# Second-pass tile loads of a mixture-of-experts kernel: each waits for a counted number of hand-overs, in place of all 38

## The chip, the cores and the metric

The kernel runs on one core of a Trainium2 chip. The metric is the device time of one execution in microseconds; the time before is the median of three runs. One more execution was taken by the hardware profiler, and the trace and the page that are read here are of that one.

A core has five engines that run side by side and wait for each other through semaphores: TensorE (PE, matrix products; PEld is its weight load), VectorE (DVE), ScalarE (ACT), GpSimd (POOL) and SyncE (SP). SP and POOL issue the transfers (DMAs) that matter here.

## The reference

`x` holds 128 sequences of 32 tokens with 128 features: 4096 tokens. Each token is normalised (over features, then over its sequence), and scaled and shifted by a vector made from the sequence's subject. Then a router picks two of eight experts, and the token's result is x plus the two experts' outputs, weighted:

```python
h = h_norm * gamma[:, None, :] + beta[:, None, :]
h_flat = h.reshape(-1, D)
probs = jax.nn.softmax(h_flat @ router_w, axis=-1)
gates, idx = jax.lax.top_k(probs, TOPK)          # TOPK = 2
gates = gates / gates.sum(-1, keepdims=True)
combine = jnp.zeros((N, E)).at[jnp.arange(N)[:, None], idx].add(gates)
hid = jax.nn.relu(jnp.einsum('nd,edf->nef', h_flat, exp_w1) + exp_b1)   # FF = 512
eout = jnp.einsum('nef,efd->ned', hid, exp_w2) + exp_b2
y = jnp.einsum('ned,ne->nd', eout, combine)
return x + y.reshape(x.shape)
```

## The kernel before, in words

**Stages.** The tokens stand in 32 chunks of 128, and 8 chunks make a set (4 sets). For each set the kernel normalises, routes and computes for each token its lower expert (class A, experts 0 to 6) and its higher expert (class B, experts 1 to 7), and the place of its row in a table `rows` in device memory. The table has a region for each class and expert. A row carries the normalised token, x, both gates, both places and the token's number (261 floats). POOL's `send` (line 344) scatters each chunk's 128 rows to the class A regions.

Then two passes over tiles of 128 rows of one expert follow, with 38 tiles in each (`NA`, the most that the counts can need; unused ones load rows that are marked as nowhere). Tile i goes through these steps:

- SP's `load` (line 257) reads the tile's row number from `row_of` into a register (line 259), waits until the ring buffer is free (line 262: buffer i % 16 is free when tile i-16 has been stored), and loads 128 rows (line 263).
- PE transposes the tile (`turn_rows`, line 834), DVE copies it to SBUF (line 731) and copies the expert's first weights (line 708).
- PE makes the first product (line 842, 8 matmuls in the profile), ACT applies bias and relu (line 477), PE makes the second product (line 856), DVE adds the second bias (line 715), and multiplies by the gate and adds to x in the tile (line 720).
- POOL stores the tile. In pass 1 (`hand_on`, line 357) it scatters the rows to the class B regions of their tokens' higher experts, by a place that each row carries. In pass 2 (`give_back`, line 365) it scatters the finished x rows to the output. Each store adds 16 to the semaphore `returned` of its buffer when it lands.

PE works on three tiles at once: in step i of the loop at line 860 it transposes tile i, makes the first product of tile i-1 and the second of tile i-2. The loop is written once for each pass, so at the end of pass 1 the last products are made before tile 38 is transposed. DVE's loop at line 723 has the same form.

**Order on the queues.** SP takes its instructions in order: the loads of pass 1, in four parts as the sets' rows arrive (lines 267 to 273), then `fill(1)` (line 276), which stores seven blocks of 128 empty rows behind the last row of each class B region, then waits for the list of pass 2 and for the fills to land (lines 279, 280). Lines 281 and 282 then wait until all 38 hand-overs have landed, and only then come the loads of pass 2 (line 283). POOL sends all 32 chunks (`SENT_AHEAD` is 32, so the loop at line 376 is empty), then hands on 38 tiles, then gives back 38.

**The lists.** `list_first` (line 604) orders pass 1's tiles by set and, within a set, by expert. A set holds the full tiles that its tokens complete, and the last set also the tiles that remain part full; `seg_end` holds the running end of each set's and expert's tiles in rows, `seg` their lengths. `list_second` (line 632) orders pass 2's tiles by expert alone. It is made by DVE within pass 1, at tile 6 (`LIST_AT`, line 732); PE turns it round by two small matmuls (`list_turned`, line 800), and DVE writes it out as integers at tile 8 (`tiles_out`, line 648). `settle` lets the next DVE instruction wait for the one before; an instruction without it is followed at once.

A row of higher expert e comes from tiles of pass 1 whose lower expert is below e.

Of the kernel before, what the change touches and what calls it, by code (L numbers as in the profile page):

```python
# [16 lines left out]
E, FF = 8, 512  # L17
S, SE, SH, S2 = 32, 64, 128, 64
P = 128
FC = FF // P  # L20

CHUNKS = B * T // P
# [3 lines left out]
SETS = 4  # L26
# [17 lines left out]
NA = TILES_BY[-1]  # L44
NT = CLASSES * NA
ZEROS_AT = CLASSES * HALF
TABLE_ROWS = ZEROS_AT + (CE - 1) * P
SENT_AHEAD = 32
LIST_AT = 6
NOWHERE = 1 << 20  # L50
RING = 16
# [9 lines left out]
def conditional_moe_kernel(nc, x, ids, ln_g, ln_b, subj_emb, hyp_w1, hyp_b1, hyp_w2, hyp_b2,  # L61
# [5 lines left out]
    with ctx:  # L67
        def sb(name, shape, dt=fp32):
            return ctx.enter_context(nc.sbuf_tensor(name, shape, dt))

        def sem(name):
            return ctx.enter_context(nc.semaphore(name))
# [80 lines left out]
        jump_b = sb("jump_b", [P, E + 1])  # L153
        next_expert_b = sb("next_expert_b", [P, E])
        passed_b = sb("passed_b", [P, E])
        steps_by_b = sb("steps_by_b", [P, 2, E])
        whole_b = sb("whole_b", [P, E], i32)
        whole_b2 = sb("whole_b2", [P, E], i32)
        tile_no_b = sb("tile_no_b", [P, 2])
        fill_f = sb("fill_f", [1, CLASSES, E])  # L160
        row_of = sb("row_of", [1, NT], i32)
        bias_of = sb("bias_of", [1, NT], i32)
        expert_of = sb("expert_of", [1, NT], i32)
        fill_at = sb("fill_at", [1, CLASSES, E], i32)
        tile_in = sb("tile_in", [P, RING, ROW])
        hT = sb("hT", [P, 2, P])
# [13 lines left out]
        pPos = [ps[:, 7 - n % 2, 64:64 + KET] for n in range(SETS)]  # L180
        pTot = [ps[:, 7 - n % 2, 192:192 + CLASSES * E] for n in range(SETS)]
        pB1 = ps[:, 6, 208:208 + E * FC]
        pList = [ps[0:1, 6, 256:256 + 2 * NA], ps[0:1, 4 + LIST_AT % 2, 256:256 + 2 * NA]]

        pHid = [ps[:, 2 * n:2 * n + 2, 0:2 * P].rearrange("p b (c r) -> p b c r", r=P) for n in range(2)]
        pTile, pY = [ps[:, 4 + n, 0:P] for n in range(2)], [ps[:, 6 + n, 0:D] for n in range(2)]
# [19 lines left out]
        filled = sem("filled")  # L206
        loaded = [sem(f"loaded{n}") for n in range(RING)]
        returned = [sem(f"returned{n}") for n in range(RING)]
        tile_ps, tile_sb, hid_ps, hid_sb, y_ps, y_sum, y_sb = (
            sem(n) for n in ("tile_ps", "tile_sb", "hid_ps", "hid_sb", "y_ps", "y_sum", "y_sb"))  # L210
        weights_ready = sem("weights_ready")
# [5 lines left out]
        def uses(n, tiles):  # L217
            return 16 * len(range(n, tiles, RING))
# [5 lines left out]
        @block.sync  # L224
        def _(sp):
            for s in range(SETS):
                c = slice(s * SET, (s + 1) * SET)
                sp.dma_start(X[:, c, :], x_rows[:, c, :]).then_inc(x_in[s], 16)
                if s == 0:
                    sp.dma_start(b_hyp1[:, :], column(hyp_b1)).then_inc(bias_in, 16)  # L230
                    sp.dma_start(b_hyp2[:, :], column(hyp_b2)).then_inc(bias_in, 16)
                    sp.dma_start(b_sty1[:, :], column(sty_b1)).then_inc(bias_in, 16)
                    sp.dma_start(b_gam[:, :], column(sty_b2[0:D])).then_inc(bias_in, 16)
                    sp.dma_start(b_bet[:, :], column(sty_b2[D:2 * D])).then_inc(bias_in, 16)
                if s == 1:
                    sp.dma_start(w_router[:, :], router_w).then_inc(norm_in, 16)
                    sp.dma_start(g_col[:, :], column(ln_g)).then_inc(norm_in, 16)
                    sp.dma_start(b_col[:, :], column(ln_b)).then_inc(norm_in, 16)
            sp.dma_start(b1raw[:, :], exp_b1.rearrange("e (c p) -> (e c) p", p=P)).then_inc(b1_in, 16)
            sp.dma_start(W1[:, :].rearrange("d (e f) -> d e f", e=E), exp_w1.rearrange("e d f -> d e f")).then_inc(w1_in, 16)  # L240
            sp.dma_start(B2[:, :], exp_b2.rearrange("(a e) d -> a (e d)", a=1).to_broadcast([P, E * D])).then_inc(b2_in, 16)
            sp.dma_start(W2[:, :].rearrange("p (n d) -> p n d", d=D), exp_w2.rearrange("e (c p) d -> p (e c) d", p=P)).then_inc(w2_in, 16)


            sp.wait_ge(consts, 1)
            sp.dma_start(rows[ZEROS_AT:TABLE_ROWS, :].rearrange("(n p) w -> p n w", p=P),
                         filling[:, :].rearrange("p (a w) -> p a w", a=1).to_broadcast([P, CE - 1, ROW])).then_inc(filled, 16)


            def fill(m):  # L250
                sp.wait_ge(fill_ready, 1)
                for e in range(m, m + CE):
                    r = sp.value_load(fill_at[0:1, m, e:e + 1], min_val=0, max_val=TABLE_ROWS - P)
                    sp.dma_start(rows[bass.ds(r, P), :], filling[:, :]).then_inc(filled, 16)


            def load(i):
                k = i % RING
                r = sp.value_load(row_of[0:1, i:i + 1], min_val=0, max_val=TABLE_ROWS - P)  # L259
                if i >= RING:  # L260

                    sp.wait_ge(returned[k], uses(k, i))
                sp.dma_start(tile_in[:, k, :], rows[bass.ds(r, P), :]).then_inc(loaded[k], 16)


            sp.wait_ge(tiles_ready, 1)
            for p in range(SETS):
                for q in range(p * SQ, (p + 1) * SQ):
                    sp.wait_ge(sent[q], 16 * QUAD)
                if p == SETS - 1:  # L270
                    sp.wait_ge(filled, 16 * (CE + 1))
                for i in range(TILES_BY[p - 1] if p else 0, TILES_BY[p]):
                    load(i)
                if p == 1:
                    fill(0)
            fill(1)


            sp.wait_ge(tiles_ready, 2)
            sp.wait_ge(filled, 16 * (CLASSES * CE + 1))  # L280
            for n in range(RING):
                sp.wait_ge(returned[n], uses(n, NA))
            for i in range(NA, NT):
                load(i)
            for n in range(RING):
                sp.wait_ge(returned[n], uses(n, NT))

        @block.gpsimd
        def _(pool):
# [81 lines left out]
                                        bounds_check=last_token, oob_is_err=False).then_inc(returned[k], 16)  # L371


            for c in range(SENT_AHEAD):
                send(c)
            for c in range(SENT_AHEAD, CHUNKS):
                if (c - SENT_AHEAD) % 2 == 0:
                    hand_on((c - SENT_AHEAD) // 2)
                send(c)
            for i in range((CHUNKS - SENT_AHEAD + 1) // 2, NA):  # L380
                hand_on(i)
            for i in range(NA, NT):
                give_back(i)

# [100 lines left out]
        def _(dve):  # L485
# [146 lines left out]
            def list_second():  # L632
                settle(V.tensor_scalar(whole_b[:, :], come[:, 1, SETS, :], float(P - 1), None, ALU.add))
                settle(V.tensor_scalar(whole_b2[:, :], whole_b[:, :], P.bit_length() - 1, P.bit_length() - 1,
                                       ALU.logical_shift_right, ALU.logical_shift_left))
                settle(V.tensor_copy(seg_b[:, 0, :], whole_b2[:, :]))
                settle(V.tensor_tensor_scan(seg_end_b[:, 1:E + 1], ones[:, 0:E], seg_b[:, 0, :], 0.0, ALU.mult, ALU.add))
                V.tensor_scalar(jump_b[:, E:E + 1], seg_end_b[:, E:E + 1], -1.0, float(ZEROS_AT), ALU.mult, ALU.add)
                V.tensor_scalar(passed_b[:, :], seg_end_b[:, 1:E + 1], at[:, 0:1], None, ALU.is_le)
                settle(V.tensor_tensor(jump_b[:, 0:E], first[:, 1, 0, :], seg_end_b[:, 0:E], ALU.subtract))  # L640
                V.tensor_tensor(steps_by_b[:, 1, :], passed_b[:, :], next_expert_b[:, :], ALU.mult)
                settle(V.tensor_tensor(seg_b[:, 2, :], jump_b[:, 1:E + 1], jump_b[:, 0:E], ALU.subtract))
                settle(V.tensor_tensor(steps_by_b[:, 0, :], passed_b[:, :], seg_b[:, 2, :], ALU.mult))
                settle(V.tensor_reduce(tile_no_b[:, :], steps_by_b[:, :, :], AX.X, ALU.add))
                V.scalar_tensor_tensor(tile_no_b[:, 0:1], tile_no_b[:, 0:1], float(HALF - REGION), at[:, :], ALU.add, ALU.add).then_inc(list_ready, 1)


            def tiles_out(m):
                tiles = slice(m * NA, (m + 1) * NA)
                dve.wait_ge(list_ps, m + 1)  # L650
                row, expert = pList[m][:, 0:NA], pList[m][:, NA:2 * NA]
                V.tensor_scalar(bias_of[:, tiles], expert, float(FC), None, ALU.mult)
                V.tensor_scalar(expert_of[:, tiles], expert, float(FF), None, ALU.mult)
                V.tensor_copy(row_of[:, tiles], row).then_inc(tiles_ready, 1)
                dve.wait_ge(tiles_ready, m + 1)
# [86 lines left out]
        def _(pe):  # L742
# [57 lines left out]
            def list_turned(m):  # L800
                pe.wait_ge(list_ready, m + 1)
                no = tile_no_b if m else tile_no
                for a in range(2):
                    last = mm(pList[m][:, a * NA:(a + 1) * NA], no[:, a:a + 1], ident[:, 0:NA], start=True, stop=True)
                last.then_inc(list_ps, 1)

# [89 lines left out]
```

## Time and profile before

| | us |
|---|---|
| median of 3 runs | 268.46 |
| lowest and highest of them | 268.18, 270.17 |
| the profiled execution | 267.3 |
| its span, first to last instruction | 265.3 |
| PE busy | 196.0 |
| DVE busy | 148.9 |
| ACT busy | 125.9 |
| POOL busy | 111.4 |

Times in the trace are in microseconds from the span's start. A row of a timeline is one instruction, or several alike merged (x8), with its start and length; in brackets stands how long its engine was idle before it, and what ended that. The chain of work that ended last is followed back from the last instruction, at each step to what released it. PEclk is the clock that TensorE was granted, as a share of 2.4 GHz: 1.00 is 2.4 GHz and 0.50 is 1.2 GHz. Where rows are rounded to 0.01 us, sums can differ by as much.

### The profile page before, as it was taken

What the parts mean: (1) busy time and instruction counts of PE and PEld (TensorE: products, weight loads), DVE (VectorE), ACT (ScalarE), POOL (GpSimd) and SP (SyncE); (2) the same over time, 40 slices, a digit from 0 to 9 for tenths busy, and PEclk for the clock granted to TensorE, in tenths of its full rate; (3) what the DMA queues carried; (4) which work ended last, traced back from release to release, by engine and by line L of the source; (5) the groups of instructions that cost most, each with busy time, mean ns of one, the idle gap of its engine ahead of it and who ended that gap; (6) DMA issues with size and microseconds to landing.
All of it is one profiled execution on the core that took longest, in us unless ns stands there. A gap on an engine that the chain in (4) does not pass through costs nothing.

```text
span 265.3 us, 6651 instructions
## 1 busy us (share of the span) xinstructions
PE 196.0 (74%) x1505; PEld 189.4 (71%) x1505; DVE 148.9 (56%) x570; ACT 125.9 (47%) x375; POOL 111.4 (42%) x146
## 2 busy tenths in 40 slices
PE   0472918649163299999999999429999999999910
PEld 0262918548162199899999999419999999999910
DVE  0499678565855236765656566213656565656410
ACT  0586463656130045556565656205656565656500
POOL 7000037173652714445454545600554545454540
PEclk9996565757755569999999999957999999999995
DMA  5999003021120555566644521124553343311000
GB/s 156 281 385 348 18 25 108 32 93 71 60 101 20 149 160 174 162 176 202 198 147 131 184 86 46 49 62 123 146 153 102 103 113 102 97 33 37 30 6 0
DMA packets 26420, 30.96 MB, mean 117 GB/s; under 512 B 4931, under 2 KB 21638, under 8 KB 26385
## 3 DMA queue, kind: packets, MB, share of 16 engines
q1 hardware_dynamic: 21264, 19.68, 26.1%
q0 software_dynamic: 4576, 10.66, 11.5%
q8 instruction: 14, 0.23, 0.4%
q10 hardware_dynamic: 544, 0.22, 0.3%
q14 instruction: 22, 0.17, 0.3%
HBM read 17.22 MB, written 14.52 MB: 120 GB/s over the span
## 4 chain that ended last, share of the span: by engine, by line
PE 70%; DVE 15%; DMA 4%; issue 2%; ACT 2%; SPq 1%; POOL 1%; POOLq 0%; ACTq 0%; DVEq 0%
PE ps L842 27%; PE ps L856 26%; PE ps L779 5%; PE ps L834 3%; PE ps L769 3%; PE ps L787 2%; DVE hT_all L549 2%; DVE inst L534 2%; DMA tile_in<-rows 2%; DMA emb<-in_L_cond_subj_emb_dram 2%; DVE hT_all L552 1%; DVE Z L668 1%; DMA rows<-tile_in 1%; SPq L259 1%; PE ps L796 1%
## 5 line engine op out<-in xcount | busy, mean ns | idle before, releaser
L477 ACT ACTIVATE hid<-ps,B 128x128 f32<-128x128 f32 x304 | 87.4, 367 | 84.1 <-PE ps L842 83.9
L842 PE MATMUL ps<-hT,w_tile 128*128 128x128 f32 x608 | 84.4, 284 | 0.8 <-DVE hT L731 0.6
L856 PE MATMUL ps<-W,hid 128*128 x608 | 81.0, 276 | 0.6 <-ACT hid L477 0.6
L842 PEld LDWEIGHTS ps<-hT,w_tile 128*128 128x128 f32 x608 | 77.2, 199 | 1.7 <-issue 1.3
L856 PEld LDWEIGHTS ps<-W,hid 128*128 128x128 f32 x608 | 74.7, 193 | 1.0 <-issue 1.0
L368 POOL DMA_INDIRECT out_dram<-tile_in x38 | 37.3, 982 | 46.4 <-DVE tile_in L720 46.0
L350 POOL DMA_INDIRECT rows<-H x32 | 31.4, 982 | 56.4 <-DVE H L597 47.8
L360 POOL DMA_INDIRECT rows<-tile_in x38 | 37.6, 990 | 40.8 <-DVE tile_in L720 40.2
L715 DVE TENSOR_TENSOR y<-ps,B 128x128 f32<-128x128 f32 x76 | 22.2, 292 | 46.8 <-PE ps L856 46.8
L708 DVE COPY w_tile<-W 128x512 f32 x76 | 32.5, 427 | 15.9 <-issue 8.3
L779 PE MATMUL ps<-w_router,hT_all 128*128 128x8 f32 x64 | 14.2, 360 | 25.1 <-DVE hT_all L552 25.1
L779 PEld LDWEIGHTS ps<-w_router,hT_all 128*128 128x128 f32 x64 | 14.0, 330 | 25.6 <-issue 25.6
L834 PE MATMUL ps<-ident,tile_in 128*128 128x128 f32 x76 | 21.7, 286 | 13.4 <-DMA tile_in<-rows 13.4
L731 DVE COPY hT<-ps 128x128 f32<-128x128 f32 x76 | 21.6, 284 | 11.8 <-PE ps L834 11.8
L720 DVE SCALAR_TENSOR_TENSOR tile_in<-y,tile_in 128x128 f32<-128x128 f32 x76 | 26.0, 344 | 0.0
L834 PEld LDWEIGHTS ps<-ident,tile_in 128*128 128x128 f32 x76 | 11.2, 147 | 14.3 <-issue 12.1
L422 ACT ACTIVATE H<-ps 128x512 f32<-128x512 f32 x8 | 4.8, 599 | 21.5 <-PE ps L787 21.5
L769 PE MATMUL ps<-center,Z 128*128 128x128 f32 x64 | 12.8, 383 | 0.2 <-DVE Z L668 0.2
L769 PEld LDWEIGHTS ps<-center,Z 128*128 128x128 f32 x64 | 12.3, 295 | 0.5 <-issue 0.5
L403 ACT ACTIVATE Z<-H,st 128x128 f32<-128x128 f32 x24 | 9.6, 481 | 0.2
L787 PE MATMUL ps<-ident,hT_all 128*128 128x128 f32 x32 | 7.8, 425 | 0.0
L787 PEld LDWEIGHTS ps<-ident,hT_all 128*128 128x128 f32 x32 | 7.0, 247 | 0.0
(166 smaller groups left out, 119.8 us busy)
## 6 DMA issues: line engine op xcount, KB each, us to landing
tile_in<-rows SPq DMA_DIRECT2D x76, 130.5 KB, 2.2
H<-in_x_dram SPq DMA_DIRECT2D x4, 512.0 KB, 4.7
W<-in_L_cond_exp_w_dram SPq DMA_DIRECT2D x1, 2048.0 KB, 9.4
rows<-filling SPq DMA_DIRECT2D x14, 130.5 KB
rows<-filling SPq DMA_DIRECT2D x1, 783.0 KB
rows<-tile_in POOLq DMA_INDIRECT x38, 2.9
out_dram<-tile_in POOLq DMA_INDIRECT x38, 2.3
B<-in_L_cond_exp_b_dram SPq DMA_DIRECT2D x1, 512.0 KB, 11.1
```

The source lines that it names most:

```text
L350: pool.indirect_dma_start(out=rows[:, :], out_offset=bass.IndirectOffsetOnAxis(ap=H[:, c, GO_A:GO_A + 1].bitcast(i32), axis=0), in_=H[:, c ...
L360: pool.indirect_dma_start(out=rows[:, :], out_offset=bass.IndirectOffsetOnAxis(ap=tile_in[:, k, GO_B:GO_B + 1].bitcast(i32), axis=0), in_= ...
L368: pool.indirect_dma_start(out=token_rows, out_offset=bass.IndirectOffsetOnAxis(ap=tile_in[:, k, TOKEN:TOKEN + 1].bitcast(i32), axis=0), in ...
L477: last = act.activation(hid[:, i % 2, c, :], pHid[i % 2][:, c // 2, c % 2, :], ACT.Relu, bias=B1[:, bass.ds(b[i] + c, 1)])
L708: V.tensor_copy(w1_tile[:, k % 4, :], W1[:, bass.ds(w, FF)]).then_inc(weights_ready, 1)
L715: V.tensor_tensor(y[:, n % 4, :], pY[n % 2], B2[:, bass.ds(w[n] // FC, D)], ALU.add).then_inc(y_sum, 1)
L720: V.scalar_tensor_tensor(tile_in[:, k, D:2 * D], y[:, n % 4, :], tile_in[:, k, gate_at:gate_at + 1], tile_in[:, k, D:2 * D], ALU.mult, ALU ...
L769: last = mm(pZc[q % 4][:, a * P:(a + 1) * P], Z[:, QUAD * q + a, :], center[:, :], start=True, stop=True)
L779: last = mm(pLogit[s][:, (c - s * SET) * E:(c - s * SET + 1) * E], hT_all[:, c * P:(c + 1) * P], w_router[:, :], start=True, stop=True)
L834: nc.tensor.transpose(pTile[i % 2], tile_in[:, k, 0:D], ident[:, :]).then_inc(tile_ps, 1)
L842: last = mm(pHid[i % 2][:, c // 2, c % 2, :], w1_tile[:, i % 4, c * P:(c + 1) * P], hT[:, i % 2, :], start=True, stop=True)
L856: last = mm(pY[i % 2], hid[:, i % 2, c, :], W2[:, bass.ds(w + c * D, D)], start=(c == 0), stop=(c == FC - 1))
```

## The change

Pass 2's loads no longer stand behind 16 waits for all hand-overs. POOL counts landed hand-overs in order in a new semaphore `handed`: after it has issued hand-over i, it waits until hand-over i-3 (`LANDING`) has landed, and adds one. DVE's second list gets a third column: for each tile the end, in rows, of the last set's tiles of pass 1 through the expert below the tile's own; `tiles_out` divides it by 128, makes it at least 1 and writes it to `need_of`. A load of pass 2 reads this number into a second register and waits until `handed` has reached it. The loop of `send` and `hand_on` is rewritten; the order of POOL's transfers stays as it was.

```diff
...
-SENT_AHEAD = 32
+LANDING = 3
...
-        steps_by_b = sb("steps_by_b", [P, 2, E])
+        steps_by_b = sb("steps_by_b", [P, 3, E])
+        upto = sb("upto", [P, E])
...
-        tile_no_b = sb("tile_no_b", [P, 2])
+        tile_no_b = sb("tile_no_b", [P, 3])
...
+        need_of = sb("need_of", [1, NA], i32)
...
             def load(i):
                 k = i % RING
                 r = sp.value_load(row_of[0:1, i:i + 1], min_val=0, max_val=TABLE_ROWS - P)
+                if i >= NA:
+                    n = sp.value_load(need_of[0:1, i - NA:i - NA + 1], min_val=1, max_val=NA)
                 if i >= RING:
 
                     sp.wait_ge(returned[k], uses(k, i))
+                if i >= NA:
+                    sp.wait_ge(handed, n)
                 sp.dma_start(tile_in[:, k, :], rows[bass.ds(r, P), :]).then_inc(loaded[k], 16)
...
             sp.wait_ge(filled, 16 * (CLASSES * CE + 1))
-            for n in range(RING):
-                sp.wait_ge(returned[n], uses(n, NA))
             for i in range(NA, NT):
                 load(i)
...
-            for c in range(SENT_AHEAD):
+            def settled(i):
+                pool.wait_ge(returned[i % RING], uses(i % RING, i + 1))
+                pool.sem_inc(handed, 1)
+
+            for c in range(CHUNKS):
                 send(c)
-            for c in range(SENT_AHEAD, CHUNKS):
-                if (c - SENT_AHEAD) % 2 == 0:
-                    hand_on((c - SENT_AHEAD) // 2)
-                send(c)
-            for i in range((CHUNKS - SENT_AHEAD + 1) // 2, NA):
+            for i in range(NA):
                 hand_on(i)
+                if i >= LANDING:
+                    settled(i - LANDING)
+            for i in range(NA - LANDING, NA):
+                settled(i)
...
                 settle(V.tensor_tensor_scan(seg_end_b[:, 1:E + 1], ones[:, 0:E], seg_b[:, 0, :], 0.0, ALU.mult, ALU.add))
+                rest = (SETS - 1) * E
+                V.tensor_copy(upto[:, 1:E], seg[:, 0, rest + 1:rest + E])
+                V.tensor_copy(upto[:, 0:1], seg_end[:, rest + 1:rest + 2])
...
                 settle(V.tensor_tensor(seg_b[:, 2, :], jump_b[:, 1:E + 1], jump_b[:, 0:E], ALU.subtract))
+                V.tensor_tensor(steps_by_b[:, 2, :], passed_b[:, :], upto[:, :], ALU.mult)
...
                 row, expert = pList[m][:, 0:NA], pList[m][:, NA:2 * NA]
+                if m:
+                    V.tensor_scalar(need_of[:, :], pList[m][:, 2 * NA:3 * NA], 1.0 / P, 1.0, ALU.mult, ALU.max)
...
-                for a in range(2):
+                for a in range(3 if m else 2):
...
```

## Rows read from the trace of the kernel before

**Rows 1.** Page, part 2: TensorE and its granted clock in 40 slices of 6.63 us.

```profile
PE   0472918649163299999999999429999999999910
...
PEclk9996565757755569999999999957999999999995
```

**Rows 2.** Chain that ended last, a steady stretch of pass 1: start us, us, what.

```profile
122.97 0.89 PE ps L856 x8
123.86 0.11 PE ps L834
123.97 0.89 PE ps L842 x8
```

**Rows 3.** The same chain at the border of the passes.

```profile
168.07 1.17 PE ps L856 x8
...
169.88 0.36 DVE tile_in L720
...
171.52 2.09 DMA rows<-tile_in
...
174.75 0.35 SPq L263
...
175.15 0.27 SPq L259
...
175.87 2.01 DMA tile_in<-rows
```

**Rows 4.** Windows at the border: us, PE, PEld, DVE, ACT, POOL busy, PEclk, DMA, GB/s.

```profile
169.30:172.00 2.70, 0.00 (x0) 0.00 (x0) 0.81 (x3) 0.00 (x0) 1.88 (x3) 1.00 0.14 43
...
177.00:182.00 5.00, 4.42 (x20) 4.16 (x21) 2.06 (x6) 1.77 (x6) 0.00 (x0) 0.50 0.46 130
```

**Rows 5.** Timeline at the border: start us, us, engine, line, operation, count, [idle before].

```profile
176.99 0.45 PE L834 MATMUL ps<-ident,tile_in 128*128 128x128 f32 x1 [7.76 <-DMA tile_in<-rows]
177.47 0.29 DVE L731 COPY hT<-ps 128x128 f32<-128x128 f32 x1 [7.25 <-PE ps L834]
...
178.22 0.43 DVE L708 COPY w_tile<-W 128x512 f32 x1 [0.46 <-issue]
178.26 1.97 PE L842 MATMUL ps<-hT,w_tile 128*128 128x128 f32 x8
178.56 0.28 DVE L731 COPY hT<-ps 128x128 f32<-128x128 f32 x1
...
183.23 1.06 PE L842 MATMUL ps<-hT,w_tile 128*128 128x128 f32 x8
```

**Rows 6.** Timeline of pass 1, around the second list (tiles 1 to 8).

```profile
98.00 1.06 PE L842 MATMUL ps<-hT,w_tile 128*128 128x128 f32 x8
...
98.81 1.14 ACT L477 ACTIVATE hid<-ps,B 128x128 f32<-128x128 f32 x4 [0.96 <-PE ps L842]
...
105.44 0.15 DVE L638 TENSOR_SCALAR jump_b<-seg_end_b 128x1 f32<-128x1 f32 x1
105.51 0.25 DVE L639 TENSOR_SCALAR passed_b<-seg_end_b,at 128x8 f32<-128x8 f32 x1
...
107.63 0.30 PE L804 MATMUL ps<-ident,tile_no_b 128*1 128x38 f32 x4
...
108.07 0.28 DVE L731 COPY hT<-ps 128x128 f32<-128x128 f32 x1
...
108.50 1.13 PE L842 MATMUL ps<-hT,w_tile 128*128 128x128 f32 x8 [0.58 <-DVE hT L731]
```

**Rows 7.** Timeline of POOL, hand-over of tile 29.

```profile
157.48 0.98 POOL L360 DMA_INDIRECT rows<-tile_in  x1 [0.92 <-DVE tile_in L720]
```

**Rows 8.** Timeline of SP, the second fill.

```profile
146.49 7.42 SPq L254 DMA_DIRECT2D rows<-filling  x7
```

**Rows 9.** Line 263 (the loads of both passes): from issue to landing.

```profile
DMA to landing us min/median/max: 2.0/2.2/3.7
```

**Rows 10.** Line 360 (the 38 hand-overs): from issue to landing.

```profile
DMA to landing us min/median/max: 2.1/2.9/3.6
```

More of the change, by code:

```diff
@@ L182, in conditional_moe_kernel @@
         pB1 = ps[:, 6, 208:208 + E * FC]
-        pList = [ps[0:1, 6, 256:256 + 2 * NA], ps[0:1, 4 + LIST_AT % 2, 256:256 + 2 * NA]]
+        pList = [ps[0:1, 6, 256:256 + 2 * NA], ps[0:1, 4 + LIST_AT % 2, 256:256 + 3 * NA]]
         pHid = [ps[:, 2 * n:2 * n + 2, 0:2 * P].rearrange("p b (c r) -> p b c r", r=P) for n in range(2)]
@@ L208, in conditional_moe_kernel @@
         returned = [sem(f"returned{n}") for n in range(RING)]
+        handed = sem("handed")
         tile_ps, tile_sb, hid_ps, hid_sb, y_ps, y_sum, y_sb = (
```

## The prediction, made before the changed kernel was run

> **What bounds the kernel now.** I read the page's slices first. In [rows 1], slices counted from 0, TensorE (PE) is full in slices 14 to 24 and again in 27 to 37. Between lie two slices with 4 and 2 tenths; the clock is at 9 nearly throughout, but 5 and 7 in slices 26 and 27, where PE stood and came back. The full stretches are the two passes over the tiles. Then I read the chain of work that ended last. Within a pass it runs on PE alone [rows 2]: second product 0.89 us, transpose 0.11, first product 0.89, so one tile each 1.89 us, with nothing of SP, POOL or a DMA in it. What these do inside a pass has slack.
>
> At the border the chain leaves PE [rows 3]. PE ends the last second product of pass 1 at 168.07 + 1.17 = 169.24. VectorE (DVE) adds the last y (from 169.88, 0.36), POOL issues the last hand-over (its transfer starts at 171.52 and lands after 2.09, at 173.61), SP passes its 16 waits of line 282, and at 174.75 it issues the first load of pass 2. The timeline shows PE's side: the transpose at 176.99 comes after 7.76 us of idle that a load ended [rows 5]. The windows add the clock [rows 4]: it is still 1.00 over the first 2.7 us of that idle time, and 0.50, which is the 1.2 GHz level, from 177 to 182 when PE works again. The first product of tile 40 starts at 183.23 [rows 5], and from there the rhythm is 1.89 again. This border is what the change acts on.
>
> **The change part by part.** I call tiles by their number; 38 is the first of pass 2. All sums are made on the profiled execution (267.3 us, span 265.3, so 2.0 outside the span); the median of the runs is 268.46, 1.16 more, and I carry the saving over to it unchanged.
>
> *Which hand-overs each tile needs.* I ran the reference's router over its inputs and counted tokens by lower expert, in the four sets of 1024, and by higher expert. By the list's rule this gives 4, 8, 8 and 17 real tiles of the sets in pass 1 (37 of 38), the last 17 as 3, 4, 3, 2, 2, 2, 1 for experts 0 to 6. Pass 2 has 2, 3, 3, 5, 9, 6, 7 tiles for experts 1 to 7 (35 of 38). A tile of higher expert e needs all hand-overs through expert e-1 of the last set: 23 for tiles 38 and 39, 27 for 40 to 42, 30 for 43 to 45, 32 for 46 to 50, 34 for 51 to 59, 36 for 60 to 65, 37 from 66 on. The ring of 16 buffers by itself asks that tile i-16 be handed over: 22 for tile 38, 30 for tile 46. So the counts ask for little more than the ring does.
>
> *When those loads can issue.* POOL counts hand-over i-3 right after it issues hand-over i, so "27 counted" comes with the issue of hand-over 29, at 157.48 + 0.98 = 158.46 [rows 7]; later ones follow at 1.89. SP comes to tile 38 only after its second fill, whose seven stores end issuing at 146.49 + 7.42 = 153.91 [rows 8]. Those stores have no landing time of their own; I take 3.7, the longest of a load of equal size [rows 9], so 157.6. One load now costs SP 175.87 - 174.75 = 1.12 us, of which the issue itself is 0.35 and the register read of line 259 begins with 0.27 [rows 3]. The second register read and the wait add at least 0.27 and at most 1.12 - 0.35 = 0.77; I take 0.6, since a second read repeats the whole of the first one but not its address arithmetic. That makes 1.7 per load (bounds 1.39 and 1.89). Tile 38 then issues near 158.8 and tile 40 near 162.2. Even with 3.7 to land they are there at 162.5 and 165.9.
>
> *When PE wants them.* The loop over the passes is not changed, so the pipeline still drains and fills. PE is done at 169.24 and transposes tiles 38 and 39 at once. DVE ends its last addition at 169.88 + 0.36 = 170.24 and copies tile 38, 0.28, until 170.52. From a copy's end to the product is 108.50 - 108.35 = 0.15 us [rows 6], so the first product of 38 starts at 170.67. DVE's next copy of weights starts 0.46 after the tile copy and the next tile copy 0.34 later and lasts 0.28 [rows 5]: 171.60; the first product of 39 starts at 171.75 and ends at 172.64. ScalarE starts 0.81 after a first product begins and needs 1.14 [rows 6]: hid of 38 is there at 172.62, and with 0.1 for the signal its second product starts at 172.72. Then 0.89 + 0.11 [rows 2], and the first product of tile 40 starts at **173.7** in place of 183.23: **9.5 us less**. Tiles 38 to 40 are wanted from 169.2 to 171.6, 5.7 us or more after they land; later tiles gain slack, since SP's 1.7 is below 1.89. PE pauses about 1 us here, and [rows 4] show the clock still at 1.00 after 2.7 us of idle, so I count on 2.4 GHz throughout. Next to bind is that drain and fill: without it tile 40 would come some 2 us sooner still.
>
> *The second list.* In pass 1 the list of pass 2 already holds DVE up: the copy at 108.07 comes late and PE idles 0.58 [rows 6]. Three unsettled DVE instructions join (two into upto, one product) and the reduction grows by 8 columns. An unsettled one costs 105.51 - 105.44 = 0.07 [rows 6], so 0.2 us, all on the path; the ends are 0 and, at the 0.15 to 0.25 that these rows list as durations, 0.6. I take 0.2 because DVE's own start-to-start is the nearest row. The Trainium skill ("VectorE: DVE Perf Modes", section "The DRAIN you can't avoid") says that the next DVE instruction doesn't start until the pipe of the one before is empty. Line 639 starting 0.07 us into the 0.15 of line 638 does not agree for such small instructions; by the page the three would cost their full durations, some 0.5, and the sum would be 258.3 in place of 258.0.
>
> *Costed at nothing.* One more matmul for the list: two took 0.30, and 0.15 more fits in PE's 0.58 of idle [rows 6]; uncovered it is 0.15. The instruction for need_of, at most the 0.25 of the longest small one in [rows 6], runs on DVE while PE is in the products that start at 108.50 (1.13 and 0.89 on); uncovered it is that 0.25. POOL's 38 waits and increments: it idles 0.92 before each hand-over [rows 7], and hand-over i-3 was issued 5.7 us earlier against a landing of at most 3.6 [rows 10]; queued behind are the next hand-over and the ring, which have 5 us or more. SP's wait on the count has only later loads behind it. The 16 loads that move into pass 1 share DMA engines with hand-overs; a hand-over may go from 2.1 to 3.6 [rows 10], which the slack covers.
>
> Sum: 267.3 - 9.5 + 0.2 = 258.0 for the profiled execution, and 268.46 - 9.3 = **259.2 us** for the median (-3.5%). A measurement of this kernel can tell about 1% (2.7 us) from no change.
>
> **Rivals.** *The clock falls at the border all the same.* For it: PE pauses there, twice, and the clock did fall in this place. Against it: 2.7 us of full idle at 1.00 [rows 4]. At 1.2 GHz the first product of 38 to that of 40 took 183.23 - 178.26 = 4.97 [rows 5]; at full clock I have 3.03. Costs 1.9: 261.1 median.
>
> *The change doesn't do what it says.* SP takes loads in order, so one count that is too high at the front, or a POOL count that reaches SP only behind the last hand-over, holds tile 38 until 173.61 as now. Against it: 23 are counted with the issue of hand-over 25, four tiles before that of 29 at 157.48 [rows 7], some 18 us before the border. The price is the list's 0.2 and one register read: about 269.0.
>
> *Slower: SP becomes the bound of pass 2.* Each load now takes two register reads and two waits on one queue. Tile 75 issues at 158.8 + 37p with pitch p, plus 2.2 to land [rows 9]; PE wants it at 173.6 + 34 x 1.89 = 237.9. SP binds from p = 2.08 and eats the whole gain at 2.08 + 9.3/37 = 2.33. Against it: the upper bound is 1.89. At p = 2.5 pass 2 ends 0.42 x 37 = 15.6 us late and the median is 268.46 - 9.3 + 15.6 = 274.8.
>
> **How the numbers follow.** Forecast 0.86, clock 0.04, no effect 0.05, SP as the bound 0.05 (0.03 of it beyond p = 2.4, slower by over 1%; 0.02 below 2.25, still faster by over 1%). Faster by over 1%: 0.86 + 0.04 + 0.02 = 0.92; within 1%: 0.05; slower: 0.03. Range of the forecast: list 0 to 0.6, 0.7 either way for the fill reckoned from single rows, and the spread of the runs (268.18 to 270.17, so 0.3 down and 1.7 up); as these ends will hardly meet I take 257.5 to 261.1. Widened a little for an unseen term, and towards the clock case: 257.2 to 261.5.
>
> **What would show it.** Right: PE's idle before the first transpose of pass 2 falls from 7.76 to under 0.5, no load ends it, the granted clock stays at 1.00 through the border, tile 40's first product follows the last second product of pass 1 by about 5.6 us in place of 15.2, loads of line 263 appear from about 159 on in pass 1 at 1.4 to 1.9 us each, and PE's idle near 108 grows by about 0.2. Wrong: a load still ending an idle of microseconds at or after the border (the count or SP is late), PE gaps in pass 2 ended by loads (SP binds), or a clock of 0.50 after it.

## The result and the profile after

The changed kernel takes 259.73 us (median of 4 runs, 258.92 to 260.44) against 268.81 before (4 runs): a ratio of 0.9655 (95% interval 0.9605 to 0.9705), 9.1 us less. The forecast was 259.2, in a range of 257.2 to 261.5. The profiled execution of the changed kernel took 260.08 us with a span of 258.0. Its lines are numbered anew: the loads are line 270 (263 before), transposes 849 (834), first products 857 (842), second products 871 (856), tile copies 746 (731), hand-overs 365 (360).

The page's slices (part 2, 6.45 us each) no longer show the hole between the passes of [rows 1]: TensorE (PE) is full from slice 15 to 37 but for 8 tenths in slice 17 (the second list) and 7 in slice 26 (the border), and the clock stays at 9 from slice 16 to 37.

```profile
PE   0471927729365059989999999979999999999900
...
PEclk9996595755755557999999999999999999999985
```

The chain that ended last still leaves PE once at the border, but only for VectorE (DVE) to finish the last y and copy tile 38. SP, POOL and the two DMAs of [rows 3] are gone from it.

```profile
169.75 1.17 PE ps L871 x8
...
171.08 0.29 DVE y L730
...
171.81 0.08 DVE tile_in L735
171.90 0.21 DVE hT L746
172.11 0.14 issue
172.25 1.13 PE ps L857 x8
...
174.50 1.15 PE ps L871 x8
175.65 0.11 PE ps L849
175.76 0.06 issue
175.82 1.13 PE ps L857 x8
```

The timeline of all engines there, for [rows 5]:

```profile
169.75 1.15 PE L871 MATMUL ps<-W,hid 128*128 x8 [0.37 <-ACT hid L486]
...
170.74 0.38 PE L849 MATMUL ps<-ident,tile_in 128*128 128x128 f32 x2
...
172.25 1.13 PE L857 MATMUL ps<-hT,w_tile 128*128 128x128 f32 x8 [1.12 <-DVE hT L746]
```

Both transposes (x2) follow the last second product with no idle time, where one came after 7.76 us before. The next idle is 1.12 us and DVE ends it. Tile 40's first product starts 175.82 - 169.75 = 6.07 us after the last second product of pass 1 started; before it was 183.23 - 168.07 = 15.16 [rows 3, 5]. The border gave 9.09 us, all of the gain.

The granted clock, for [rows 4] (windows; the column ahead of the last two is PEclk):

```profile
169.30:172.00 2.70, 1.45 (x11) 1.14 (x10) 1.47 (x6) 0.21 (x1) 1.39 (x3) 1.00 0.39 113
172.00:182.00 10.00, 9.58 (x81) 9.21 (x82) 5.33 (x18) 5.70 (x20) 4.04 (x4) 1.00 0.41 105
```

SP's own timeline shows the fills and then the loads of pass 2, for [rows 8]:

```profile
148.08 7.49 SPq L257 DMA_DIRECT2D rows<-filling  x7
158.78 65.47 SPq L270 DMA_DIRECT2D tile_in<-rows  x38
```

The first load issues 12 us before PE transposes that tile at 170.74, and the 38 loads are (65.47 - 0.33) / 37 = 1.76 us apart on average.

### The profile page after: what moved, and what is told of

The parts are those of the page before. It is cut to its first block, busy times and chain, and to the rows that moved or that the text cites. A ratio compares the mean times of both kernels' runs of the same rounds, so it can differ in the third digit from the quotient of the medians.

```text
span 258.0 us, 6841 instructions
## 1 busy us (share of the span) xinstructions
PE 194.9 (76%) x1507; PEld 188.6 (73%) x1507; DVE 149.0 (58%) x574; ACT 125.7 (49%) x375; POOL 111.6 (43%) x146
## 4 chain that ended last, share of the span: by engine, by line
PE 70%; DVE 16%; DMA 3%; issue 2%; ACT 2%; ACTq 1%; SPq 1%; DVEq 1%; POOLq 0%; POOL 0%
PE ps L857 27%; PE ps L871 26%; PE ps L794 6%; PE ps L784 4%; PE ps L849 3%; PE ps L802 2%; DVE hT_all L558 2%; DVE inst L543 2%; DMA w_sty<-in_L_cond_sty_w_dram 2%; DMA tile_in<-rows 1%; DVE hT_all L561 1%; DVE Z L683 1%; PE ps L811 1%; PE ps L809 1%; DVE stats L516 1%
## 5 line engine op out<-in xcount | busy, mean ns | idle before, releaser
L857 PE MATMUL ps<-hT,w_tile 128*128 128x128 f32 x608 | 82.7, 280 | 1.9 <-DVE hT L746 1.8
L857 PEld LDWEIGHTS ps<-hT,w_tile 128*128 128x128 f32 x608 | 75.7, 196 | 2.8 <-issue 2.1
```

Source lines behind the costliest of these rows:

```text
L857: last = mm(pHid[i % 2][:, c // 2, c % 2, :], w1_tile[:, i % 4, c * P:(c + 1) * P], hT[:, i % 2, :], start=True, stop=True)
```

## The experiments

The kernel before was timed beside each group again: 268.95 us (23 runs) with the first four, 268.83 (13 runs) with the others. All ratios are against it.

**All 38 asked for, with the machinery left in.**

```diff
-V.tensor_scalar(need_of[:, :], pList[m][:, 2 * NA:3 * NA], 1.0 / P, 1.0, ALU.mult, ALU.max)
+V.tensor_scalar(need_of[:, :], pList[m][:, 2 * NA:3 * NA], 1.0 / P, float(NA), ALU.mult, ALU.max)
```

> The changed kernel with every tile of pass 2 asking for all 38 hand-overs; list, counter, second register read and POOL's waits all stay. Theory (the gain is the border wait alone, and the machinery costs next to nothing): the gain is gone. The list costs 0.2; SP has read its registers before the last landing and issues tile 38's load some 1 us sooner than line 282 let it, but the load of tile 39 follows after 1.76 in place of 1.12, and PE wants both before a product; together 268.9 us against 268.8 before, and PE's idle before the first transpose of pass 2 is 7 to 8 us, ended by a load, with the clock at 0.50 after it. Rival (part of the gain comes from the rewritten loops or from SP's shorter list of waits): 263 to 267 us. Rival (the machinery is dear and the gain hid it): over 271 us.

Measured: 268.22 us, ratio 0.9973 (0.9937 to 1.001). The gain is gone, and the list's third column, the counter and the second register read cost nothing that can be measured (at most 0.3 us by the interval). The timeline shows the old picture: loads at 174.33, a transpose behind 6.91 us of idle that a load ended, a second transpose behind another load.

```profile
174.33 10.41 SPq L270 DMA_DIRECT2D tile_in<-rows  x7
...
176.61 0.45 PE L849 MATMUL ps<-ident,tile_in 128*128 128x128 f32 x1 [6.91 <-DMA tile_in<-rows]
...
178.20 0.45 PE L849 MATMUL ps<-ident,tile_in 128*128 128x128 f32 x1 [1.15 <-DMA tile_in<-rows]
```

**The kernel before, with PE kept busy over the wait.**

```diff
 for tiles in (range(0, NA), range(NA, NT)):
     for i in range(tiles.start, tiles.stop + 2):
...
+    if tiles.stop == NA:
+        for n in range(30):
+            mm(ps[:, 5, 256:256 + P], ident[:, :], ident[:, :], start=True, stop=True)
```

> The kernel before, with 30 matmuls of no use put behind the last second product of pass 1 (identity by identity, to a PSUM area that nobody reads, about 30 x 0.22 = 6.7 us of PE, in the 7.76 us that it idles there). Theory (of the 9.1 us, about 2 are the clock that falls in the wait and 7 the wait itself): the clock stays at 1.00 through the border, the products from tile 38 to tile 40 take 3.0 us in place of 4.97, and the time is 266.9 us (268.8 - 1.9). Rival (the clock costs nothing here, since loads come no faster than PE at half clock wants them): 268.8. Rival (all the gain of the change is the clock): 260.

Measured: 268.09 us, ratio 0.9954 (0.9921 to 0.9988), so 0.9 us less, within 0.3 to 2.1. The added products (each stands as two in the profile) hold PE, and the clock stays at 1.00 in every window from 165 to 186 us.

```profile
171.56 6.86 PE L875 MATMUL ps<-ident 128*128 128x128 f32 x60
...
179.39 0.30 PE L835 MATMUL ps<-ident,tile_in 128*128 128x128 f32 x1 [0.96 <-DMA tile_in<-rows]
...
180.61 0.30 PE L835 MATMUL ps<-ident,tile_in 128*128 128x128 f32 x1 [0.93 <-DMA tile_in<-rows]
...
180.75 1.12 PE L843 MATMUL ps<-hT,w_tile 128*128 128x128 f32 x8
...
182.39 1.13 PE L843 MATMUL ps<-hT,w_tile 128*128 128x128 f32 x8 [0.41 <-DVE hT L732]
...
184.40 1.13 PE L843 MATMUL ps<-hT,w_tile 128*128 128x128 f32 x8
```

From tile 38's first product to tile 40's it takes 184.40 - 180.75 = 3.65 us in place of 4.97 [rows 5]. The wait itself is as long as before: tile 38's first product starts 180.75 - 170.57 = 10.18 us after the last second product of pass 1 did, 178.26 - 168.07 = 10.19 in the kernel before [rows 3, 5]. I had expected 3.0 for the filling; in the changed kernel, where the chain shown above stays on PE from there on, it takes 175.82 - 172.25 = 3.57 at full clock too. So of the 9.1 us the clock is worth about 1.3 to 1.4 by the profiles (0.9 by the medians) and the wait the rest. A rival by which the clock was the whole gain falls, and the one by which it cost nothing falls by little.

**No drain at the border.**

```diff
-for tiles in (range(0, NA), range(NA, NT)):     # in PE's loop and in DVE's
+for tiles in (range(0, NT),):
```

> The changed kernel with PE's and DVE's loops run over all 76 tiles at once, in place of pass by pass, so that the pipeline neither drains nor fills at the border. This works here because tile 38 to 40 need 23 and 27 hand-overs; with a routing that asks tile 38 for the last hand-overs it could not proceed. Theory (what is left of the border is drain and fill): in the changed kernel the first product of tile 37 starts at 167.43 and that of tile 40 at 175.82, 8.39 apart in place of 3 x 1.895 = 5.69; this goes, and the time is 259.7 - 2.7 = 257.0 us. Rival (loads, the register read or the counts hold PE up at the border, and only hide behind the drain): 259 or more, with PE gaps ended by loads near tile 40.

Measured: 256.85 us, ratio 0.9532 (0.9487 to 0.9577), 2.9 us below the changed kernel; 2.7 were expected. First products of tiles 37 and 40 now start 5.68 us apart, three steps of 1.89, and no load holds PE up:

```profile
167.57 1.06 PE L857 MATMUL ps<-hT,w_tile 128*128 128x128 f32 x8
...
173.25 1.06 PE L857 MATMUL ps<-hT,w_tile 128*128 128x128 f32 x8
```

So the border that is left in the changed kernel is drain and fill, not loads. This is the fastest version here, but it counts on the routing: a token mix in which tile 38 needs the last hand-overs would leave PE waiting for a load that waits for products which stand behind it in PE's queue.

**Needs as constants.**

```diff
-    n = sp.value_load(need_of[0:1, i - NA:i - NA + 1], min_val=1, max_val=NA)
-    sp.wait_ge(handed, n)
+    sp.wait_ge(handed, NEEDS[i - NA])     # 23, 23, 27, 27, 27, 30, ...
```

and without the third column of the list, `upto` and `need_of`.

> The changed kernel with the needs as constants in SP's waits (23, 23, 27, ... as counted from these inputs), so without the third column of the list, need_of and the second register read. Theory (the register machinery costs the list's 0.2 us and nothing else): 259.5 us, PE's idle at the second list back from 0.68 to about 0.58, loads of pass 2 1.12 apart on SP, and no change at the border. Rival (the register read or the wait on a register delays PE somewhere): 258.5 or less.

Measured: 259.39 us, ratio 0.9638 (0.9595 to 0.9681). That is 0.3 us below the changed kernel, less than the spread of either (258.56 to 260.88 here, 258.92 to 260.44 there), so no price of the register shows in the time. The first five loads of pass 2 issue (4.94 - 0.33) / 4 = 1.15 us apart, as expected; over all 38 it is 1.72, since later ones wait for their buffers. One detail missed: PE's idle at the second list was to fall back to 0.58 and was 0.88.

```profile
108.45 0.43 DVE L714 COPY w_tile<-W 128x512 f32 x1 [0.83 <-issue]
...
109.68 1.13 PE L848 MATMUL ps<-hT,w_tile 128*128 128x128 f32 x8 [0.88 <-DVE hT L737]
```

DVE stood 0.83 us in "issue" ahead of its weight copy, 0.57 in the changed kernel. The list itself is back to its old length: from the tile copy ahead of it to its last instruction's start it takes 2.10 us here and before, and 2.31 or 2.32 in the seven kernels with the third column. These seven do not agree among themselves on the idle times behind it (DVE's 0.57 to 0.74, PE's 0.68 to 0.88), so the 0.88 here tells nothing of the constants; what sets it was not tried.

**The register read twice.**

```diff
     n = sp.value_load(need_of[0:1, i - NA:i - NA + 1], min_val=1, max_val=NA)
+    n = sp.value_load(need_of[0:1, i - NA:i - NA + 1], min_val=1, max_val=NA)
```

> The changed kernel with the read of need_of done twice for each load of pass 2, so SP's work for a load grows by one more register read, about 0.6 us, from the 1.76 us between loads that the changed kernel's trace shows to about 2.36. Theory (SP's pitch is hidden by the lead of the first loads only up to a point that can be reckoned): tile 38 issues near 159.4, tile 75 at 159.4 + 37 x 2.36 = 246.7 and lands 2.2 later at 248.9; PE wants it at 177.7 + 33 x 1.895 = 240.2; so pass 2 ends 8.7 us late: 268.4 us, with PE gaps ended by loads through most of pass 2 and none at the border. Rival (SP is off the path in pass 2 whatever it does, since 16 buffers decouple it): 259.7.

Measured: 266.54 us, ratio 0.9921 (0.9893 to 0.9949): 6.8 us above the changed kernel, where 8.7 were expected. SP's timeline and the windows (first busy column PE) show why:

```profile
157.98 85.12 SPq L271 DMA_DIRECT2D tile_in<-rows  x38
```

```profile
190.00:206.00 16.00, 16.00 (x145) 15.94 (x144) 10.02 (x35) 9.39 (x34) 7.93 (x9) 1.00 0.32 89
...
216.00:245.00 29.00, 26.99 (x218) 24.45 (x217) 15.32 (x52) 14.24 (x51) 12.39 (x13) 1.00 0.33 89
```

```profile
227.00 2.55 SPq L271 DMA_DIRECT2D tile_in<-rows  x2
...
229.50 0.27 PE L850 MATMUL ps<-ident,tile_in 128*128 128x128 f32 x1
```

Loads are (85.12 - 0.33) / 37 = 2.29 us apart: the second read added 0.53, not 0.6, and 37 x 0.07 = 2.6 us of the reckoned delay falls away. PE runs at its full rate up to 206 (145 matmul records in 16 us, 9.1 for each us) and behind the loads from 216 on (7.5). The lead of 12 us is used up and SP does become the bound, but later than expected: not most of pass 2 but its last 17 tiles. Tile 44 is transposed 8.6 us after its load issued, tiles 59 to 75 only 2.4 to 2.9 us after (the lines above show tile 68, 2.50 us), and these loads take 2.1 to 2.2 us to land. No idle of PE is put down to a load there; PE's gaps of 0.3 us stand between a transpose and the next first product and are called "issue". The trace shows what fills them: PE's sequencer reads the expert number into a register for the next second product, and that read comes up once the load has landed. At the transpose of 227.05 it runs from 226.90 to 227.48, and the first product starts at 227.64; in the changed kernel's full pipeline the same read is over at 159.51, ahead of the transpose at 159.85.

**Later first loads.** The needs raised to at least 32, and in a second kernel to 34.0 in the same place:

```diff
-V.tensor_scalar(need_of[:, :], pList[m][:, 2 * NA:3 * NA], 1.0 / P, 1.0, ALU.mult, ALU.max)
+V.tensor_scalar(need_of[:, :], pList[m][:, 2 * NA:3 * NA], 1.0 / P, 32.0, ALU.mult, ALU.max)
```

> The changed kernel with the needs of pass 2 raised to at least 32, so that the first loads issue after hand-over 34 in place of when SP gets there. Theory (only landing before PE's demand counts, and the clock falls only after a long pause): tile 38 lands about 1.1 us after PE wants it, and the next loads follow 1.76 apart, so tile 40's first product comes 1.6 to 2.2 us later than in the changed kernel, and the clock stays at 1.00: 261.5 us. Rival (any wait at the border brings the half clock and most of the old time back): 265 or more.

> The same with needs of at least 34, counted after hand-over 36. Theory: tile 38 lands 4.4 us after PE wants it and tile 39 1.8 later; that is longer than PE idled in the kernel before when its clock fell (some 3.2 us after it stopped), so the clock falls too: 4.9 us for the loads and 1.4 for the clock, 266.0 us. Rival (the wait alone counts): 264.2.

Measured: 261.19 us, ratio 0.9741 (0.9682 to 0.98), and 264.64 us, ratio 0.9862 (0.981 to 0.9914). With 32 the timeline gives this:

```profile
167.79 0.98 POOL L365 DMA_INDIRECT rows<-tile_in  x1 [0.91 <-DVE tile_in L735]
167.79 15.88 SPq L270 DMA_DIRECT2D tile_in<-rows  x10
...
171.77 0.30 PE L849 MATMUL ps<-ident,tile_in 128*128 128x128 f32 x1 [1.45 <-DMA tile_in<-rows]
```

Tile 38's load lands in time: its transpose at 170.03 has no idle before it. The load of tile 39 then ends 1.45 us of idle, and the windows show the clock at 1.00 throughout. The median is 1.5 us above the changed kernel, where 1.8 was forecast; in the profile tile 40's first product starts 7.22 us after the last second product of pass 1 started, 1.15 more than the 6.07 of the changed kernel, where 1.6 to 2.2 was forecast. With 34:

```profile
170.08 0.98 POOL L365 DMA_INDIRECT rows<-tile_in  x1 [0.52 <-DVE tile_in L735]
170.08 17.11 SPq L270 DMA_DIRECT2D tile_in<-rows  x11
...
172.27 0.45 PE L849 MATMUL ps<-ident,tile_in 128*128 128x128 f32 x1 [3.20 <-DMA tile_in<-rows]
```

```profile
172.00:173.00 1.00, 0.45 (x1) 0.18 (x1) 0.25 (x1) 0.00 (x0) 0.35 (x1) 0.59 0.27 66
173.00:174.00 1.00, 0.04 (x1) 0.07 (x1) 0.47 (x2) 0.00 (x0) 0.00 (x0) 0.50 0.38 114
```

PE comes back at 172.27 after 3.20 us of idle; the clock, 1.00 up to 172, reads 0.59 over the microsecond from 172 and then 0.50. The median lies 4.9 us above the changed kernel, between the 6.3 of my theory and the 4.5 of its rival, so by the time alone the two aren't told apart; the clock column does tell that it fell. In its profile tile 38's first product starts 6.29 us after the last second product of pass 1 did (2.50 in the changed kernel), so 3.8 for the loads, and tile 40's 5.42 later (3.57). These 1.85 are not the clock alone: the load of tile 40 lands at 175.53, its transpose starts at 175.97, and tile 39's first product stands behind that. At the same low clock the kernel before took 4.97 [rows 5]. My 4.9 for the loads was too much because the count came sooner than I had reckoned. I had counted from the end of POOL's hand-over 34 (36); both timelines show the load issue in the hundredth in which that hand-over *starts*, 0.98 earlier. The chain of the kernel with 32, with POOL's increment (line 381), SP's wait (269) and the issue (270), shows the order:

```profile
167.56 0.03 POOLq L381
...
167.60 0.02 SPq L269
...
167.79 0.36 SPq L270
```

The increment for hand-over 31 stands behind hand-over 34 in POOL's program, and comes 0.23 us before the time at which that is shown to start.

**No lag in POOL's count.**

```diff
-LANDING = 3
+LANDING = 0
```

> The changed kernel with LANDING 0: POOL waits for each hand-over to land before it turns to the next. Theory (POOL's waits cost nothing only because they come three tiles late): a hand-over takes POOL its 3.0 us to land and some 0.3 more, 3.3 in place of the 1.89 of a tile, so hand-over 37 lands near 102.7 + 38 x 3.3 = 228 in place of 176; the ring passes that on to PE from about tile 30, and tile 53 waits for it: 290 to 300 us. Rival (the landing overlaps, since hand-overs queue anyway): 260 to 265.

Measured: 301.67 us (two runs), ratio 1.1231 (1.1157 to 1.1306). A hand-over now starts behind the landing of the one before, 3.3 us apart in these rows, and the ring hands that on to PE:

```profile
146.72 0.98 POOL L365 DMA_INDIRECT rows<-tile_in  x1 [2.37 <-DMA rows<-tile_in]
149.98 0.98 POOL L365 DMA_INDIRECT rows<-tile_in  x1 [2.28 <-DMA rows<-tile_in]
```

The waits (in total, times, longest) show it at PE's transposes:

```profile
PE ps L849 <- DMA tile_in<-rows: 24.4, 22, 4.1
```

From the first hand-over, at 102.25, to the first store of pass 2, at 235.24, which waits for the last landing, the 38 take 3.5 us each, a little over my 3.3. TensorE's granted clock averages 0.87 from 175 to 240 us, which I had not reckoned with either; how much each adds to put the time above my 290 to 300 was not separated. With its lag of three tiles the wait that the change adds on POOL is free, and with none it costs 42 us; lags of one and two were not run.

## Why the prediction was right

**What bounds the kernel.** Right. With all 38 asked for, everything but the early release is in place and the time is that of before.

**When the loads issue.** Tile 38 was reckoned for 158.8 and issued at 158.78, but partly by luck: the seven fills ended at 148.08 + 7.49 = 155.57, 1.7 later than in the trace of before (all of the border is as much later in this execution), and SP then waited 1.8 us for them where I allowed 3.7. Loads are 1.76 apart against the 1.7 taken from bounds of 1.39 to 1.89, and a register read measures 0.53 against 0.6. One step was wrong, without weight here: "27 counted" was put at the end of POOL's hand-over 29 (158.46), and the count comes before that hand-over is shown to start (in the changed kernel at 158.92, the hand-over at 159.15, 1.7 later than before like the rest). SP reaches the load of tile 40 more than 3 us later.

**Drain and fill.** The first product of 38 was to start 2.60 us after the last second product of pass 1 started, and starts 2.50 after. The way from there to tile 40 was put at 3.03 and takes 3.57: tile 38's second product starts 2.25 after its first (2.05 reckoned; ScalarE's hid is done at 173.12 + 1.14 = 174.26, and from there it is 0.24, where I took 0.1), and it and the step to tile 40 take 1.32, where I took 0.89 + 0.11 from the full pipeline [rows 2]. Of these 0.32, 0.10 lie in the second product (the next transpose starts 0.99 after it, at 175.49) and 0.22 between that transpose and the first product (0.33 in place of 0.11), where PE's register read of the expert number ends only at 175.65. That is the mis-sized term: the border gave 9.09 in place of 9.5. That drain and fill is what binds next, at some 2 us, was right and too low: without it the kernel gains 2.9.

**The clock.** Right: 1.00 through the border with a pause of 1.12 us and, in the kernel with needs of 32, of 1.45. The rival that it falls all the same was priced at 1.9; the profiles measure it at 1.3 (PE kept busy) and 1.4 (before against after); the 1.85 with needs of 34 holds a late load as well.

**The second list.** Right for DVE: three unsettled instructions made its list 0.21 us longer (2.10 to 2.31, from the tile copy ahead of it to its last instruction), and 0.2 was forecast. Before:

```profile
104.42 0.28 DVE L731 COPY hT<-ps 128x128 f32<-128x128 f32 x1
...
106.52 0.16 DVE L645 SCALAR_TENSOR_TENSOR tile_no_b<-tile_no_b,at 128x1 f32<-128x1 f32 x1
```

After, with the three that joined (lines 648, 649 and 655):

```profile
106.09 0.28 DVE L746 COPY hT<-ps 128x128 f32<-128x128 f32 x1
...
107.11 0.32 DVE L648 COPY upto<-seg 128x7 f32<-128x7 f32 x1
107.19 0.24 DVE L649 COPY upto<-seg_end 128x1 f32<-128x1 f32 x1
...
107.91 0.17 DVE L655 TENSOR_TENSOR steps_by_b<-passed_b,upto 128x8 f32<-128x8 f32 x1
...
108.40 0.16 DVE L658 SCALAR_TENSOR_TENSOR tile_no_b<-tile_no_b,at 128x1 f32<-128x1 f32 x1
```

That all of it is on the path is not shown: first products of tiles 6 and 7 lie 3.03 us apart after and 2.86 before, but 3.17 in the kernel with constants, whose list is as short as before. The prediction set against its 0.2 that an instruction waits until the pipe of the one before is empty. The same section of the Trainium skill ("VectorE: DVE Perf Modes", section "The DRAIN you can't avoid") goes on that a next one that is not held starts earlier. The rows agree with that second part: the three are listed with 0.32, 0.24 and 0.17 us, which together would be 0.73, and the list grew by 0.21.

**Costs put at nothing.** The counter, the register read and POOL's waits are together below what can be measured (268.22 against 268.95 with all of them and no early release). The rival by which SP becomes the bound did not come true, but its reckoning nearly did: at the 2.29 us between loads that one more read gives, it makes (2.29 - 2.08) x 37 = 7.8 us, and the time was 6.8 longer.

**The sum.** 268.81 - 259.73 = 9.1 against 9.3 in medians. The profiled execution, 260.08 in place of 258.0, differs by more, because its first pass began later: tile 2's first product starts at 99.58 in place of 98.00 [rows 6], in a stage that the change does not touch. The lower end of the range was added up wrongly: 0.2, 0.7 and 0.3 down from 259.2 give 258.0, where 257.5 stands; the measured time is above both.

## What to carry to other kernels

Where a stage waits for the whole of the one before, ask of each piece what it really reads; here the order of the first stage's work let the first loads go out 12 us before PE wanted them, and a count in a register is enough to tell. Put such a count some steps behind the work that it counts, so that the counting engine never waits, and check the pitch of the queue that reads it: the same change with one more register read for each load would have given most of the gain back. What then remains at the border is the pipeline's own drain and fill, which can be read off as the gap between the last products of one stage and the first steady product of the next.

## What the runs showed of the hardware that was not expected

POOL's semaphore work that stands behind an indirect DMA in the program does not wait for that DMA instruction to end. In the kernels with needs of 32 and 34 the increment comes at 167.56 and 169.85, and the hand-over ahead of it in the program is shown from 167.79 and 170.08, 0.23 us later, with a length of 0.98. SP's own steps from its wait to the issue take 0.19 us, so that the load issues in the very hundredth of the hand-over's start is chance.

A pipeline that fills is slower than its steady state by more than its waits. After a pause the next transpose starts 0.99 us after a second product does (169.75 to 170.74 and 174.50 to 175.49 in the changed kernel) in place of 0.89, at the same granted clock of 1.00. And PE's register read, which ends ahead of the transpose in the full pipeline, holds up the first product behind the transpose while the pipeline fills, and again where PE runs just behind its loads.
